# A vision tower's attention stage: the router carried as eight more columns

### What is the reference?

```python
h = restored @ dense_w + dense_b                     # restored: patches + pos_emb, 16 x 1024 x 256
h = concatenate([cls_tok, h], axis=1)                # 16 x 1025 x 256
n = layernorm(h)                                     # no scale, no shift
Q, K, V = rope(n @ W_Q), rope(n @ W_K), n @ W_V
h = h + (einsum('bqd,bkd->bqk', Q, K) * decay) @ V   # decay[n, m] = GAMMA ** (n - m) for n >= m, else 0
t = layernorm(h)
logits = t @ router_w.T                              # 8 experts
rw, re = top_k(softmax(logits), 2); rw = rw / sum(rw)
out = h + (t + sum over the two experts of rw * (gelu(t @ w1[e] + b1[e]) @ w2[e] + b2[e]))
```

### What was edited?

The router is a product with the normed rows, and what enters those rows is linear in what the stage sums up. The change takes the router's weights less their mean over the channels, multiplies the dense matrix, the position term, the bias and the value matrix with them once at the start, and keeps the eight resulting columns beside the 256 channels: the tokenizer's product, the values, the states, the retention and the residual are 264 columns wide. The logits are then the last eight columns of the residual, scaled by the row's inverse deviation on VectorE. The transposes of the normed rows, ScalarE's copies of them and the router's product go, but for the one class token. Rows of 264 no longer fit two to a bank, so a tile of these products has a bank of its own, the pairs are handed out anew, and waits follow them. VectorE's and GpSimd's order in a turn changes, and the router leaves out the softmax's own sum, which the renormalization of the two shares cancels.

```diff
 TOKENS = B * (S + 1)
+DX = D + E
+QKV = 2 * KC * D + KC * DX
...
-        h0 = sb("h0", [P, NJ, TILES, D])
-        h1 = sb("h1", [P, TILES, D])
+        h0 = sb("h0", [P, NJ, TILES, DX])
+        h1 = sb("h1", [P, TILES, DX])
...
-        v_sb = sb("v_sb", [P, NJ, TILES, D])
+        v_sb = sb("v_sb", [P, NJ, TILES, DX])
...
-        z_sb = sb("z_sb", [P, NJ * TILES, KC, D])
+        z_sb = sb("z_sb", [P, NJ * TILES, KC, DX])
...
                 wait(pe, rope_mult, 2 * own(i, j, -1))
+                wait(pe, v_done, 2 * own(i, j, -1))
                 for c in range(TILES):
                     x = [lambda k, half=half: half[:, k, c * P:(c + 1) * P] for half in (x_hi, x_lo)]
                     w = [lambda k, half=half: half[:, k, :] for half in (dense_hi, dense_lo)]
-                    mm = split_product(half_bank(pair[0], c), x, w, True)
+                    mm = split_product(own_bank(pair[0], pair[2], c), x, w, True)
                     if c % 2:
                         mm.then_inc(h0_mm, 1)
...
-                    pe.wait_ge(lg_done, both(i, j, -2) if lives(i, j, -2) else 1)
+                    wait(pe, z_done, states_through(i, j, -1))
                     pe.wait_ge(h0_done, 2 * own(i, j))
...
                 wait(pe, z_done, states_through(i, j, -1))
                 for c in range(TILES):
                     x = [lambda k, half=half: half[:, k, c * P:(c + 1) * P] for half in (a_hi, a_lo)]
-                    w = [lambda k, half=half: half[:, 2, k, :] for half in (qkv_hi, qkv_lo)]
-                    mm = split_product(half_bank(pair[2], c), x, w, True)
+                    w = [lambda k, half=half: value(half)[:, k, :] for half in (qkv_hi, qkv_lo)]
+                    mm = split_product(own_bank(pair[2], pair[3], c), x, w, True)
                     if c % 2:
                         mm.then_inc(v_mm, 1)
...
                 pe.wait_ge(rope_done, 2 * own(i, j))
+                wait(pe, h1_done, 2 * both(i, j, -1) if lives(i, j, -1) else 0)
...
                 pe.wait_ge(v_done, 2 * own(i, j))
+                if lives(i, j, 1):
+                    pe.wait_ge(h0_done, 2 * own(i, j, 1))
...
                 for c in state_tiles(j):
-                    if c == 0:
+                    if c == 1:
                         pe.wait_ge(p_done, own(i, j))
-                    elif c == 1:
                         pe.wait_ge(placed, 1 if first_turn(i, j) else both(i, j, -2))
+                    elif c == 3:
+                        pe.wait_ge(z_done, states_through(i, j, -1) + 1)
                     if c % 2 == 0:
                         pe.wait_ge(kt_done, 2 * own(i, j, -1) + 1 + c // 2)
                     for k in range(KC):
-                        mm = pe.matmul(pair[1 + c // 2][:, c % 2, k * D:(k + 1) * D],
-                                       kt_sb[:, c, k * P:(k + 1) * P], v_sb[:, j, c, :], start=True, stop=True)
+                        mm = pe.matmul(pair[c % 3][:, k, 0:DX], kt_sb[:, c, k * P:(k + 1) * P], v_sb[:, j, c, :],
+                                       start=True, stop=True)
                     mm.then_inc(dz_mm, 1)
...
+
+                if lives(i, j, 1):
+                    pe.wait_ge(v_done, 2 * own(i, j, 1))
+                    pe.wait_ge(rope_mult, 2 * own(i, j, 1) - 1)
                 pe.wait_ge(p_done, own(i, j))
...
+                    dst = own_bank(pair[3], pair[1], c)
                     for k in range(KC):
-                        pe.matmul(half_bank(pair[3], c), q_sb[:, j, k, c * P:(c + 1) * P],
-                                  z_sb[:, j * TILES + c, k, :], start=(k == 0), stop=False)
-                    mm = pe.matmul(half_bank(pair[3], c), p_sb[:, c, :], v_sb[:, j, c, :], start=False, stop=True)
+                        pe.matmul(dst, q_sb[:, j, k, c * P:(c + 1) * P], z_sb[:, j * TILES + c, k, :], start=(k == 0),
+                                  stop=False)
+                    mm = pe.matmul(dst, p_sb[:, c, :], v_sb[:, j, c, :], start=False, stop=True)
                     if c % 2:
                         mm.then_inc(o_mm, 1)
...
-            def transpose_n(i, j):
-
-                if lives(i, j, 2):
-                    pe.wait_ge(h0_done, 2 * own(i, j, 2))
-                else:
-                    pe.wait_ge(rope_mult, 2 * NB)
-                    pe.wait_ge(nt_done, 2 * both(i, j, -1))
-                transpose_tiles(rec[:, j, :, :], pair[0], normed, TILES * own(i, j, -1) + 1, TILES, nt_mm)
-
-            def logits(src, tiles):
-                for c in range(tiles):
-                    for k in range(KC):
-                        mm = pe.matmul(pair[0][:, 0, c * E:(c + 1) * E], src[:, k, c * P:(c + 1) * P],
-                                       router_sb[:, k, :], start=(k == 0), stop=(k == KC - 1))
...
+            pe.wait_ge(router_centred, 1)
+            pe.wait_ge(turned_done, 1)
+            router_columns(pair[3][:, 1, 0:KC * E], dense_t)
+            for k in range(KC):
+                mm = pe.matmul(pair[3][:, 1, KC * E:(KC + 1) * E], bias_cols_sb[:, k, :], router_c[:, k, :],
+                               start=(k == 0), stop=(k == KC - 1))
+            mm.then_inc(ext_mm, 1)
+
...
+            pe.wait_ge(ext_done, 1)
+            position(0)
...
+            for j in range(KC):
+                for k in range(KC):
+                    mm = pe.transpose(pair[0][:, 1, j * D + k * P:j * D + (k + 1) * P],
+                                      value(qkv_sb)[:, k, j * P:(j + 1) * P], ident_sb[:, :])
+            mm.then_inc(turned_mm, 1)
+            transpose_tiles(a0, pair[3], cls_normed, 0, 1, at_mm)
+            pe.wait_ge(turned_done, 2)
+            router_columns(pair[0][:, 1, 0:KC * E], value_t).then_inc(ext_mm, 1)
+            pe.wait_ge(posw_done, 1)
+            position(1)
...
             def turn(i, j):
                 if lives(i, j, 0):
                     features(i, j, 1)
-                if lives(i, j, -2):
-                    transpose_n(image(i, j, -2), j)
-                if lives(i, j, 0):
                     values(i, j)
-                if lives(i, j, -2):
-                    pe.wait_ge(nt_done, 2 * both(i, j, -2))
-                    logits(nt_sb[:, j, :, :], TILES)
...
+                for m, buf in enumerate((pair[2], pair[3])):
+                    act.wait_ge(v_mm, 2 * own(i, j, -1) + m + 1)
+                    act.activation(v_sb[:, j, 2 * m:2 * m + 2, :], buf[:, :, 0:DX], ACT.Copy).then_inc(v_done, 1)
...
-            def copy_n(i, j):
-
-                wait(act, lg_mm, both(i, j, -2))
-                copy_banks(lambda m: nt_sb[:, j, m, :], pair[0], nt_mm, 2 * both(i, j, -1), nt_done)
...
+                for m, buf in enumerate((pair[0], pair[2])):
                     dve.wait_ge(h0_mm, 2 * own(i, j, -1) + m + 1)
-                    dve.tensor_tensor(two_tiles(h0[:, j, :, :], m), pair[0][:, m, :],
-                                      two_tiles(posw, 2 * j + m), ALU.add).then_inc(h0_done, 1)
+                    at = j * TILES + 2 * m
+                    dve.tensor_tensor(h0[:, j, 2 * m:2 * m + 2, :], buf[:, :, 0:DX], posw[:, at:at + 2, :], ALU.add)\
+                        .then_inc(h0_done, 1)
...
-                    dve.scalar_tensor_tensor(z_sb[:, n + 1, :, :].rearrange("p k n -> p (k n)"),
-                                             z_sb[:, n, :, :].rearrange("p k n -> p (k n)"), DECAY,
-                                             pair[1 + c // 2][:, c % 2, :], ALU.mult, ALU.add).then_inc(z_done, 1)
+                    dve.scalar_tensor_tensor(z_sb[:, n + 1, :, :], z_sb[:, n, :, :], DECAY, pair[c % 3][:, :, 0:DX],
+                                             ALU.mult, ALU.add).then_inc(z_done, 1)
...
-                        ins = dve.scalar_tensor_tensor(h1[:, c, :], pair[3][:, m, (c % 2) * D:(c % 2) * D + D],
+                        ins = dve.scalar_tensor_tensor(h1[:, c, :], (pair[3], pair[1])[m][:, c % 2, 0:DX],
...
-            def take_logits(tiles, turn_no):
-                dve.wait_ge(lg_mm, turn_no + 1)
-                dve.tensor_copy(lg[:, 0:tiles, :], pair[0][:, 0, 0:tiles * E].rearrange("p (c e) -> p c e", e=E))\
-                    .then_inc(lg_done, 1)
+            def take_logits(turn_no):
+
+                dve.wait_ge(rstd_done[1], turn_no + 1)
+                dve.tensor_tensor(lg[:, :, :], h1[:, :, D:DX], rstd[1][:, :].unsqueeze(2).to_broadcast([P, TILES, E]),
+                                  ALU.mult).then_inc(lg_done, 1)
...
-                step(dve.tensor_reduce(zsum[:, T], expo[:, T, :], AX.X, ALU.add))
                 steps_landed()
-                step(dve.reciprocal(zrec[:, T], zsum[:, T]))
...
-                step(dve.tensor_tensor(prob[:, T, :], expo[:, T, :], zrec[:, T].unsqueeze(2).to_broadcast(shape),
-                                       ALU.mult))
-                steps_landed()
-                step(dve.tensor_tensor(picked[:, T, :], prob[:, T, :], hits[:, T, :], ALU.mult))
```

(138 more changed lines are left out.)

152 lines of the change are left out of this document (88 added, 64 removed).

### What does the profiler show before the change?

How to read it: one execution, slowest core, us unless ns; L and a number is a source line. 1 busy time by engine, 2 the same in 40 slices (tenths; PEclk the granted TensorE clock), 3 DMA queues, 4 the chain that set the end, 5 groups by cost and what they waited for, 6 DMA issues and landing times. The chain is left out here.

```text
span 1580.2 us, 30653 instructions
## 1 busy us (share of the span) xinstructions
PE 1390.8 (88%) x8818; PEld 1225.2 (78%) x8819; DVE 1024.1 (65%) x3065; ACT 763.7 (48%) x1464; POOL 1028.5 (65%) x850
## 2 busy tenths in 40 slices
PE   6999999999999999999999994498899999899992
PEld 5888888888888888888888883386787787787882
DVE  4677777777777777678678675554555555555551
ACT  2142332432422423323324331586888887888871
POOL 2436566566665565665665655257888888888887
PEclk9999999999999999999999996699999999999996
DMA  7512122122222212221221213567888888888875
GB/s 253 161 55 80 60 82 82 58 86 75 73 78 68 82 69 68 82 82 55 86 78 61 87 46 136 188 130 123 148 148 142 150 146 143 149 147 143 153 116 64
DMA packets 99266, 167.22 MB, mean 106 GB/s; under 512 B 15344, under 2 KB 75424, under 8 KB 98848
## 3 DMA queue, kind: packets, MB, share of 16 engines
q0 software_dynamic: 53824, 73.47, 25.4%
q1 hardware_dynamic: 45408, 93.34, 19.5%
HBM read 67.00 MB, written 99.76 MB: 106 GB/s over the span
## 5 line engine op out<-in xcount | busy, mean ns | idle before, releaser
L1519 POOL DMA_INDIRECT out<-raw,row_of x288 | 444.7, 1544 | 124.3 <-issue 65.9
L1150 POOL DMA_INDIRECT records<-rec,place_of x256 | 251.6, 983 | 81.6 <-issue 72.8
L1347 PE MATMUL pair<-every,g_hi 128*128 x1152 | 226.4, 288 | 52.6 <-DVE y_full L1475 51.8
L655 ACT ACTIVATE kt_sb<-pair,key_scale 128x256 f32<-128x256 f32 x128 | 50.2, 475 | 426.5 <-PE pair L473 426.5
L1347 PEld LDWEIGHTS pair<-every,g_hi 128*128 128x128 f32 x1152 | 183.8, 190 | 81.6 <-issue 81.4
L1328 PE MATMUL pair<-x_hi,w_sb 128*128 128x512 f32 x576 | 198.6, 406 | 0.0
L1466 DVE TENSOR_TENSOR g_lo<-pair,g_hi 128x512 fp32r<-128x512 f32 x144 | 92.8, 686 | 126.9 <-ACT g_hi L1399 126.9
L1347 PE MATMUL pair<-every,g_lo 128*128 x576 | 163.6, 284 | 0.0
L1408 ACT ACTIVATE raw<-y_full,share 128x256 f32<-128x256 f32 x288 | 123.1, 497 | 58.9 <-DVE y_full L1475 58.3
L396 PE MATMUL pair<-a_hi,qkv_lo 128*128 128x512 f32 x256 | 114.2, 446 | 39.3 <-DVE z_sb L812 29.6
L1119 POOL TENSOR_SCALAR var_eps<-moments 128x4 f32<-128x4 f32 (+1 forms) x66 | 15.0, 227 | 205.3 <-DVE moments L746 205.3
(11 more groups left out here) (181 smaller groups left out, 3456.5 us busy)
## 6 DMA issues: line engine op xcount, KB each, us to landing
x_in<-records SPq DMA_DIRECT2D x72, 544.0 KB, 4.6
x_sb<-x_fm SPq DMA_DIRECT2D x32, 512.0 KB, 3.3
out<-r_sb SPq DMA_DIRECT2D x32, 512.0 KB, 3.3
records<-pad SPq DMA_DIRECT2D x15, 544.0 KB, 4.6
out<-raw,row_of POOLq DMA_INDIRECT x288, 4.0
records<-rec,place_of POOLq DMA_INDIRECT x258, 2.5
raw<-w SPq DMA_DIRECT2D x16, 256.0 KB, 5.3
rope_sb<-rope SPq DMA_DIRECT2D x1, 2048.0 KB, 8.3
```

The source lines that it names most:

```text
L1150: pool.indirect_dma_start(records, bass.IndirectOffsetOnAxis(ap=place_of[:, j, n, c:c + 1], axis=0), rec[:, j, c, :], None).then_inc(scatt ...
L1347: mm = pe.matmul(dst, x[:, o, k, c * P:(c + 1) * P], w, start=(n == 0), stop=(n == 3 * KC - 1))
L1519: pool.indirect_dma_start(out, bass.IndirectOffsetOnAxis(ap=row_of[:, j, c:c + 1], axis=0), y_sb[:, j, c, :], None, compute_op=ALU.add).th ...
```

### How fast was the old version?

| what | value |
|---|---|
| time, median of 3 runs | 1584.27 us (1577.55 to 1586.44) |
| time of the profiled execution | 1582.01 us, its span 1580.2 us |
| TensorE matmul busy | 1390.8 us, 88% of the span |
| TensorE weight loads busy (they overlap the matmuls) | 1225.2 us, 78% |
| VectorE busy | 1024.1 us, 65% |
| ScalarE busy | 763.7 us, 48% |
| GpSimd busy | 1028.5 us, 65% |
| TensorE in 40 slices of 39.5 us, tenths busy | 6999999999999999999999994498899999899992 |
| VectorE in the same slices | 4677777777777777678678675554555555555551 |

### What did the forecast say?

The prediction took TensorE's list of work plus its few waits to set each first-stage turn. From 1584 us it took 79 for the shorter list and added 8 for waits and 1 more: 1514 us, between 1493 and 1542.

### Faster or slower?

Change in run time: -5.8%.

The changed kernel takes 1491.88 us (median of four runs, 1491.27 to 1492.52) where the kernel before takes 1585.36: a ratio of 0.9423, 95% interval 0.9403 to 0.9444.

A forecast was written before the change was run, and what follows sets the result against it.

The forecast's parts named there:

- eight transposes and 16 narrow router passes fewer in each turn of TensorE: First stage, TensorE: transposes, router products and the wait behind them go, 2.92 us a turn; net 2.5, 79 us in all.
- The turn is TensorE's list plus its few waits, and VectorE's earlier router brings nothing of itself.: First stage: TensorE's work plus few waits sets a turn; VectorE's router moves up, but VectorE gets little shorter; no separate gain.
- Eight columns of 256 more, sized at 0.45 us a turn.: First stage, TensorE: values, tokenizer's product, retention and states get about 3% longer, 0.03 x 14.3 us, near 0.45 us a turn.
- The wait for the states grows by 0.2 to 0.3 us a turn, 8 us in all.: Turn's head: TensorE's 1.1 us wait for VectorE's states stays and grows 0.2 to 0.3 us, 8 us in all.
- Set-up about 5 us longer, partly given back.: Before the first turn: a longer chain costs an estimated 5 us, partly regained in the last turns without logits' transposes.

### Why was the prediction right, and where its sum was off?

The prediction was a gain of 70 us, to 1514 us, by eight transposes and 16 narrow router passes fewer in each turn of TensorE; measured are 93 us, to 1491.9, just outside the stated range of 1493 to 1542. The main cause is the one it named. In turns at full clock TensorE's own work, waits taken off, falls from 26.7 to 24.2 us, 2.5 us. The forecast was also 2.5, but held a wait of 0.28 us; without it, 2.2. In 30 turns, which became 86.7 us shorter, the shorter work is some 73 us. With these passes put back, unread by anyone, the kernel took 1539.8 us, 48 us more. That is less than 73, because TensorE's waits for VectorE fell from 1.64 to 0.88 us a turn when it had more to do: the cut had exposed them.

- **"The turn is TensorE's list plus its few waits, and VectorE's earlier router brings nothing of itself."** This step was too simple. With TensorE's list left short and only VectorE's router held back until the queries were done, the kernel took 1550.1 us: 58 of the 93 us were lost again. With TensorE's work put back as well it took 1542.0, against 1539.8 with the work alone. So with VectorE's router late the shorter list brings nothing (1550.1 against 1542.0; a turn at full clock takes about 27.5 us with either), and with the long list the earlier router brings nothing that these runs can tell. VectorE's 3 us of idleness before the logits lay hidden while TensorE had the transposes and the router's passes to do, and would have set the turn without them. The change took both away at once, and only that turned the shorter list into time.
- **Eight columns of 256 more, sized at 0.45 us a turn.** Priced too high. The values took 2.90 us at 264 columns against 2.96 at 256, the tokenizer's product 3.03 against 3.04, retention 0.15 us more (5.49 against 5.34, both with a wait that lays open the end of the last pass) and the states 0.07 more: about 0.2 us a turn. That is most of the step from the forecast 2.2 us to the measured 2.5.
- **The wait for the states grows by 0.2 to 0.3 us a turn, 8 us in all.** It grew by 0.1 (1.07 to 1.17 us), and the wait for the rotated queries, which the prediction did not have, by 0.14 (0.33 to 0.47): together some 7 us, so the size came out by another wait than the one named. The wait of the queries until VectorE had read the logits, 0.32 us, went, as the prediction had counted with the router's passes. All waits together fell from 1.72 to 1.64 us a turn, 2 us in all.
- **Set-up about 5 us longer, partly given back.** Measured are 3 us saved. The set-up with the first turn grew by 10.4 us, the drain behind the last turn's head shrank by 17.7, and the second stage, started sooner, took 4 us longer. Before, the drain held another round of transposes, copies and narrow passes, with waits of 5.38, 1.60 and 4.00 us.
- **What the prediction did not have: the clock.** Before the change TensorE fell to half clock eleven times in the first stage, each time within 2 us behind the narrow passes and the wait of 0.28 to 0.37 us for VectorE that followed them:

```profile
468.14 0.50 PE L396 MATMUL pair<-a_hi,qkv_lo 128*128 128x512 f32 x1 [0.28 <-DVE lg L838]
...
469.32 1.05 PE L396 MATMUL pair<-a_lo,qkv_hi 128*128 128x512 f32 x2
470.18 0.63 PE L396 MATMUL pair<-a_hi,qkv_lo 128*128 128x512 f32 x1
```

A pass of 512 columns that takes 0.39 us elsewhere takes 0.63 here. The granted clock of three stretches of that trace, in the third column from the right:

```profile
459.00:468.00 9.00, 8.69 (x60) 7.74 (x60) 5.05 (x9) 4.38 (x9) 5.98 (x7) 1.00 0.36 120
468.90:472.20 3.30, 3.30 (x9) 2.58 (x8) 2.49 (x20) 0.18 (x1) 2.67 (x3) 0.51 0.34 127
472.20:480.00 7.80, 7.80 (x45) 7.04 (x45) 5.24 (x10) 0.00 (x0) 5.08 (x4) 0.99 0.25 85
```

From 1.00 (2.4 GHz) to 0.51 (1.2 GHz) and back. A turn with such a stretch took 29.43 us where its like took 27.87. Eight turns lost 1.56 us each, the other three up to 0.35: 13 us in all. The changed kernel has one such stretch, in a turn that is 1.2 us longer than its like. The removed passes are not enough to explain it: put back without a wait behind them they brought no half clock in any turn. With a wait of about 2 us behind them there was one in every turn (1655.2 us). But waits of about 2 us before the tokenizer's product, without any router pass, brought seven and ten as well. So what went with the change seems to be the narrow passes together with the short wait; no run had the passes with a wait of 0.3 us, and that the two together lowered the clock is read from the trace of the kernel before and not shown by a run.

So the sum of the gain is: 73 us shorter list, 12 clock, 2 waits, 3 at both ends, which with the traces' rounding makes the 89.6 us between the two spans (1580.2 and 1490.6); the medians lie 93 us apart. In the prediction's own terms it is 82 us for the list and the wait behind the router's passes (79 forecast), 7 us lost to longer waits (8 forecast), 3 saved at the ends (1 lost forecast) and 12 us of clock that the prediction did not have: the clock is the term that was missing. The split of the 86.7 us between list, waits and clock rests on the traces; no run changed the clock alone.

One part of the reordering was worth nearly as much as the removed passes are alone: with GpSimd's old order put back, the kernel took 1532.8 us, 41 us more, since the tokenizer's product then waited 1.8 us a turn for the pixels' low part, with ten half-clock stretches at these waits. The prediction had not priced it. What that order was worth while TensorE's list was long was not measured.

### What carries over to other kernels?

When work leaves the busiest engine, look at what the next engine did while that work ran: a wait that was hidden there becomes the limit, and the gain comes only if it goes too. Test it by putting back each of them alone and both together; here 48, 58 and 50 us said that they overlap. A small wait in the middle of TensorE's list is to be priced with the half clock that may stand behind it, and that is read from the granted clock and the passes' durations of the trace, not from the wait's own length.

### What did the runs show of the hardware that was not expected?

- VectorE's small steps between two tiles of SBUF end with the GpSimd product beside them: 2.30 us instead of 0.19 for 32 elements, ending 0.05 us behind it. With that product moved elsewhere the mean of the step fell from 2303 to 273 ns. VectorE's rotations, which read PSUM, kept their 1.2 us (1.21 at 415.72 to 416.93 in the kernel before, inside a GpSimd product from 415.40 to 417.78). The Trainium skill, in "SBUF — State Buffer", section "Who interferes with whom", says that a VectorE instruction with two SBUF inputs contends with a GpSimd instruction that reads SBUF, and that the order of issue decides which of the two blocks. The trace agrees: GpSimd's product began 0.11 us ahead of the step that took 2.30. One step of the kernel before does not fit so simply: it began 0.63 us ahead of the product and still ended with it. GpSimd was in a scatter's issue when it began (442.18 to 443.14); why it waited for the product too stays open.

```profile
442.52 3.06 DVE L892 TENSOR_TENSOR rec<-picked,prec 128x32 f32<-128x32 f32 x1
443.15 2.36 POOL L1129 TENSOR_TENSOR pixels_lo<-x_sb,pixels_hi 128x1024 fp32r<-128x1024 f32 x1
```

- Behind waits of about 2 us TensorE's clock fell to half in some turns and not in others (seven and ten stretches in some 30 turns), while the wait of 1.7 us at the head of every second turn after the change was followed by one stretch only. What decides between them stays open here. The Trainium skill, in "TensorE: Matmul & The Clock Gate", section "HAM oscillation — how this bites in real kernels", tells of kernels whose clock falls again and again with the gaps between bursts of matmuls, which there are waits for DMA; the run that waited 2.0 us for VectorE behind the narrow passes did so in every turn.
